# Three phases of a transformer kernel load and split their first weights in the last batch of the phase ahead of them

**Profiler page.** The page is one execution under the profiler, slowest core; times in us unless marked ns, Lnnn a source line. Parts: engine busy times, 40 slices in busy tenths (PEclk is TensorE's granted clock), DMA queues, the critical chain, the costliest instruction groups (busy, mean ns, idle before and its releaser), DMA issues. The chain is left out here.

```text
span 2743.4 us, 45387 instructions
## 1 busy us (share of the span) xinstructions
PE 2523.7 (92%) x13712; PEld 1851.3 (67%) x13712; DVE 1556.1 (57%) x4076; ACT 1264.2 (46%) x2712; POOL 1000.4 (36%) x1233
## 2 busy tenths in 40 slices
PE   7689999769999999999997699999789999999997
PEld 4367676457776767767675456666468888888886
DVE  3268787466666666675665377776454334433442
ACT  1145554248787777877777344444232111111110
POOL 0024444335656566665765134344301001110111
PEclk9889999879999999999999899999889999999999
DMA  9511222143232332323322212212142011101100
GB/s 270 158 51 60 79 74 78 57 122 98 70 93 72 89 97 76 89 69 98 97 69 60 82 46 85 73 61 76 63 135 77 4 46 50 50 10 39 50 35 16
DMA packets 129477, 207.43 MB, mean 76 GB/s; under 512 B 39903, under 2 KB 40672, under 8 KB 129264
## 3 DMA queue, kind: packets, MB, share of 16 engines
q1 hardware_dynamic: 119023, 171.36, 21.8%
q0 software_dynamic: 10240, 33.56, 3.2%
HBM read 115.87 MB, written 38.65 MB: 56 GB/s over the span
## 5 line engine op out<-in xcount | busy, mean ns | idle before, releaser
L1370 DVE CUSTOM_DVE_ANT_0 s_scores<-s_ps_score,s_mask_add 128x512 f32<-128x512 f32 x512 | 334.4, 687 | 278.8 <-PE s_ps_score L1439 275.4
L1254 POOL TENSOR_SCALAR s_probs<-s_probs,s_inv 128x512 f32<-128x512 f32 x512 | 350.0, 697 | 311.6 <-DVE s_inv L1377 310.4
L1297 ACT ACTIVATE s_probs<-s_scores,s_low_score 128x512 f32<-128x512 f32 x512 | 366.1, 717 | 83.8 <-DVE s_low_score L1370 64.8
L1619 ACT ACTIVATE m_hid<-m_ps_hid,m_b 128x512 f32<-128x512 f32 x128 | 88.3, 690 | 573.5 <-PE m_ps_hid L104 536.1
L1306 ACT COPY s_probs_t<-s_ps_turn 128x512 f32<-128x512 f32 x512 | 271.8, 581 | 141.7 <-PE s_ps_turn L1449 141.7
L795 POOL TENSOR_TENSOR x_probs<-x_probs,x_inv 128x308 f32<-128x308 f32 x256 | 195.5, 767 | 351.3 <-DVE x_inv L902 349.6
L1449 PE MATMUL s_ps_turn<-ident,s_probs 128*128 128x128 f32 x2048 | 276.6, 279 | 37.4 <-ACT s_probs_t L1306 37.4
L1449 PEld LDWEIGHTS s_ps_turn<-ident,s_probs 128*128 128x128 f32 x2048 | 236.9, 143 | 109.7 <-issue 58.6
L847 ACT ACTIVATE x_probs<-x_scores 128x308 f32<-128x308 f32 x256 | 118.1, 461 | 354.1 <-DVE x_scores L912 352.9
L1647 DVE CAST m_hh<-m_hid 128x512 fp32r<-128x512 f32 x128 | 54.3, 424 | 372.6 <-ACT m_hid L1619 372.6
L1591 POOL TENSOR_TENSOR m_res<-m_res,m_gated 128x512 f32<-128x512 f32 x32 | 41.5, 1296 | 485.9 <-DVE m_gated L1660 485.4
(11 more groups left out here) (164 smaller groups left out, 5357.9 us busy)
## 6 DMA issues: line engine op xcount, KB each, us to landing
s_stack<-s_high_part SPq DMA_DIRECT2D x512, 64.0 KB, 2.0
x_after_cross<-x_res POOLq DMA_DIRECT2D x64, 256.0 KB, 2.3
norm_x<-x_after_cross SPq DMA_DIRECT2D x16, 1024.0 KB, 8.1
s_stack<-s_with_cos SPq DMA_DIRECT2D x256, 64.0 KB, 2.0
p_w<-L_xcond_adaLN_W SPq DMA_DIRECT2D x9, 1024.0 KB, 14.9
norm_x<-x SPq DMA_DIRECT2D x8, 1024.0 KB, 5.2
x_res<-x SPq DMA_DIRECT2D x8, 1024.0 KB, 5.3
s_res<-x_after_cross SPq DMA_DIRECT2D x8, 1024.0 KB, 6.8
```

Source lines behind the costliest of these rows:

```text
L1254: pool.tensor_scalar(tile, tile, inv[:, n % PR:n % PR + 1], 0.0, ALU.mult, ALU.add).then_inc(probs_done.sem, 1)
L1297: act.activation(probs[:, n % PR, :], scores[:, n % 2, :], ACT.Exp, bias=low_score[:, n % PR:n % PR + 1], scale=-1.0, accum_out=sums[:, n ...
L1370: dve.tensor_tensor_reduce(scores[:, n % 2, :], score_ps[n % 2][:, :], mask_add[:, 2 * half + n % 2, :], 1.0, BIG, ALU.add, ALU.min, low_s ...
```

**Starting point.**

- time, median of 3 runs: 2737.27 us (2728.56 to 2740.75)
- profiled execution, span: 2743.4 us
- PE / DVE / ACT / POOL busy: 92% / 57% / 46% / 36%

**Task.**

```python
def _L0_xcond_ref(x_q, x_kv, t_vec, Wq, bq, Wkv, bkv, Wp, bp, ...):
    xq, xkv = _ada_ln(x_q, t_vec, ...), _ada_ln(x_kv, t_vec, ...)
    q = (xq @ Wq + bq).reshape(B, Lq, nh, dh)          # 16 heads of 32
    ...
    attn = softmax(einsum('bqhd,bkhd->bhqk', q, k) / sqrt(dh))   # 77 keys
    return x_q + (einsum('bhqk,bkhd->bqhd', attn, v) @ Wp + bp)

def _L1_xcond_ref(x, ...):
    x_norm = _ln(x, norm1_w) * (1 + sc_msa) + sh_msa
    q, k, v = split(x_norm @ qkv_W); q, k = rope(q), rope(k)     # 512 keys
    x = x + g_msa * (attn(q, k, v, attn_mask) @ attn_out_W)
    xc = _ln(x, normc_w) * (1 + sc_x) + sh_x
    x = x + g_x * (attn(xc @ cq_W, cond @ ck_W, cond @ cv_W, kv_mask) @ co_W)
    xm = _ln(x, norm2_w) * (1 + sc_mlp) + sh_mlp
    return x + g_mlp * (gelu(xm @ mlp_W1 + mlp_b1) @ mlp_W2 + mlp_b2)
```

**Change tried.** One tensor `weights` of 6 x [128, 4, 512] float32r lives through all phases and holds the weights of each. During the last batch of layer 0's cross phase the query and key columns of `qkv_W` are loaded and split (8 chunks, at steps 2 to 5 and 10 to 13); during the last batch of the self phase `cq_W` and `co_W` (8 chunks, at steps 18 to 21 and 24 to 27); during the last batch of layer 1's cross phase the first quarter of `mlp_W1` (4 chunks, at steps 2 to 5). They are staged in a buffer that the last batch doesn't use, and the following phase waits for them at its first matmul. The self phase still loads its value columns itself. Its mask has another staging place and is converted behind the weights, so ScalarE doesn't wait for it any more. The MLP's wait for its biases moves behind the transposes of its first batch.

```diff
...
+NEXT_WEIGHTS_AT = (2, 3, 4, 5, 10, 11, 12, 13)
...
+def shared_weights(nc, k):
+    ctx, ins = k.shared, k.ins
+    k.w = ctx.enter_context(nc.sbuf_tensor("weights", [P, 6, KC, D], F32R))
+    qkv = ins["L1_xcond_qkv_W"]
+    k.qk_weights = Weights(nc, ctx, "qk", None, KC, weight_chunks(qkv, slice(0, D), k.w[:, 0], k.w[:, 1], -SCALE)
+                           + weight_chunks(qkv, slice(D, 2 * D), k.w[:, 4], k.w[:, 5]))
+    k.x1_weights = Weights(nc, ctx, "x1", None, KC, weight_chunks(ins["L1_xcond_cq_W"], slice(0, D), k.w[:, 0], k.w[:, 1])
+                           + weight_chunks(ins["L1_xcond_co_W"], slice(0, D), k.w[:, 2], k.w[:, 3]))
+    k.up_weights = Weights(nc, ctx, "up", None, KC, weight_chunks(ins["L1_xcond_mlp_W1"], slice(0, D), k.w[:, 4], k.w[:, 5]))
 def cross_phase(nc, k, c, layer, src, dst):
+    if layer == 0:
+        shared_weights(nc, k)
...
-        wqh, wql = sb("wqh", [P, KC, D], F32R), sb("wql", [P, KC, D], F32R)
-        woh, wol = sb("woh", [P, KC, D], F32R), sb("wol", [P, KC, D], F32R)
+        wqh, wql, woh, wol = (k.w[:, n] for n in range(4))
...
-        stage = probs[:, :, :].rearrange("p n t -> p (n t)")[:, 0:2 * KC * D].rearrange("p (c n) -> p c n", n=D)
-        wt = Weights(nc, ctx, f"x{layer}", stage, 2 * KC, weight_chunks(k.ins[wq], slice(0, D), wqh, wql)
-                     + weight_chunks(k.ins[wo], slice(0, D), woh, wol))
+        if layer == 0:
+            stage = probs[:, :, :].rearrange("p n t -> p (n t)")[:, 0:2 * KC * D].rearrange("p (c n) -> p c n", n=D)
+            wt = Weights(nc, ctx, "x0", stage, 2 * KC, weight_chunks(k.ins[wq], slice(0, D), wqh, wql)
+                         + weight_chunks(k.ins[wo], slice(0, D), woh, wol))
+        else:
+            wt = k.x1_weights
+        following = k.qk_weights if layer == 0 else k.up_weights
+        following.stage = queries[0]
...
+                    if not after and n in NEXT_WEIGHTS_AT[:len(following.chunks)]:
+                        next_weights(NEXT_WEIGHTS_AT.index(n))
...
-            wt.load(sp)
             if layer == 0:
+                wt.load(sp)
...
+                    sp.wait_ge(c.scored.sem, c.scored.at(B - 2 + off, STEPS))
+                    following.load(sp, 0, KC)
                 load_vals(b)
+                if b == B - 1:
+                    following.load(sp, KC)
                 load_res(b)
...
+            def weights(i):
+                if layer == 0:
+                    wt.high(act, i * KC, i * KC + KC)
+            schedule(act, weights, score, turn, nothing, query_out, nothing, attend_out, nothing, norm, nothing, nothing,
+                     lambda i: following.high(act, i, i + 1))
...
+NEXT_X1_AT = (18, 19, 20, 21, 24, 25, 26, 27)
...
-        wh, wl = sb("wh", [P, KC, 3 * D], F32R), sb("wl", [P, KC, 3 * D], F32R)
+        wh, wl = [k.w[:, n] for n in (0, 4, 2)], [k.w[:, n] for n in (1, 5, 3)]
...
-        mask_u8 = gated[:, 0, :].bitcast(U8).rearrange("p (t n) -> p t n", t=TT)
+        mask_u8 = probs[:, PR - 1, :].bitcast(U8).rearrange("p (t n) -> p t n", t=TT)
...
-        chunks = [(w_qkv[c * P:(c + 1) * P, j * D:(j + 1) * D], wh[:, c, j * D:(j + 1) * D], wl[:, c, j * D:(j + 1) * D],
-                   -SCALE if j == 0 else 1.0) for j in range(3) for c in range(KC)]
-        wt = Weights(nc, ctx, "s", probs, PR, chunks)
-
-        def schedule(eng, weights, lag, head, tail, attend, att_out, dense_part, dense_out, norm_in, norm, norm_out, qk_split, project, project_out):
+        wt = Weights(nc, ctx, "s", probs, KC, weight_chunks(w_qkv, slice(2 * D, 3 * D), wh[2], wl[2]))
+        following = k.x1_weights
+        following.stage = vals[0]
...
+                        if n in NEXT_X1_AT:
+                            next_weights(NEXT_X1_AT.index(n))
...
-            weights(0, 3 * KC)
+            weights(0, KC)
...
+                if last:
+                    sp.wait_ge(attended.sem, attended.at(B - 2, 2 * NG))
+                    following.load(sp)
                 load_res(b, first)
+            sp.dma_start(rope[:, :, :], k.rope.rearrange("o p n -> p o n")).then_inc(rope_in, 16)
+            wt.load(sp)
             sp.dma_start(mask_u8[:, :, :], k.ins["mask_SxS_bk0"].rearrange("(t p) n -> p t n", p=P)).then_inc(mask_in, 16)
-            wt.load(sp, 0, KC)
-            sp.dma_start(rope[:, :, :], k.rope.rearrange("o p n -> p o n")).then_inc(rope_in, 16)
-            wt.load(sp, KC)
             sp.dma_start(wo[:, :, :], k.ins["L1_xcond_attn_out_W"].rearrange("(k p) n -> p k n", p=P)).then_inc(wo_in, 16)
...
-                    else:
-                        act.wait_ge(mask_done, 1)
...
                 wt.low(dve, first, end)
+                dve.wait_ge(mask_in, 16)
+                dve.tensor_scalar(mask_add[:, :, :], mask_u8[:, :, :], -BIG16, BIG16, ALU.mult, ALU.add).then_inc(mask_done, 1)
                 dve.wait_ge(mask_done, 1)
                 dve.wait_ge(rope_in, 16)
-            dve.wait_ge(mask_in, 16)
-            dve.tensor_scalar(mask_add[:, :, :], mask_u8[:, :, :], -BIG16, BIG16, ALU.mult, ALU.add).then_inc(mask_done, 1)
...
-                    if (kind, i) in (("qk", 0), ("qk", 1), ("value", 0)):
-                        pe.wait_ge(wt.low_done, KC * (1 + i if kind == "qk" else 3))
+                    if (kind, i) in (("qk", 0), ("qk", 1)):
+                        pe.wait_ge(k.qk_weights.low_done, 2 * KC)
+                    if (kind, i) == ("value", 0):
+                        pe.wait_ge(wt.low_done, KC)
...
-        w1h, w1l = sb("w1h", [P, KC, FF], F32R), sb("w1l", [P, KC, FF], F32R)
+        w1 = [(k.w[:, n], k.w[:, n + 1]) for n in (4, 0, 2)] + [(sb("w1h", [P, KC, D], F32R), sb("w1l", [P, KC, D], F32R))]
...
-            weights(0, KC)
...
-            wt.load(sp, 0, KC)
             sp.dma_start(b1[:, :], k.ins["L1_xcond_mlp_b1"].rearrange("(c p) -> p c", p=P), allow_slow_non_contiguous=True).then_inc(b_in, 16)
             sp.dma_start(b2[:, :], k.ins["L1_xcond_mlp_b2"].partition_broadcast(P)).then_inc(b_in, 16)
-            wt.load(sp, KC, 2 * KC)
+            wt.load(sp, 0, KC)
             load_x(1)
-            wt.load(sp, 2 * KC)
+            wt.load(sp, KC)
...
-                wt.high(act, first, end)
                 if first == 0:
                     act.wait_ge(b_in, 32)
+                wt.high(act, first, end)
...
-                    pe.wait_ge(wt.low_done, end_of[f - 1] if f else KC)
+                    if f:
+                        pe.wait_ge(wt.low_done, end_of[f - 1])
+                    else:
+                        pe.wait_ge(k.up_weights.low_done, KC)
...
```

More of the change, by code:

```diff
@@ L108, with __init__ @@
 class Kernel:
-    pass
+    def __init__(self):
+        self.shared = ExitStack()
 def prologue(nc, k):
@@ L646, in cross_phase, with schedule @@
         block = ctx.enter_context(nc.Block())
-        def schedule(eng, weights, score, turn, query, query_out, attend, attend_out, norm_in, norm, project, project_out):
+        def schedule(eng, weights, score, turn, query, query_out, attend, attend_out, norm_in, norm, project, project_out, next_weights):
             def entry(b, par, before, after, after2):
@@ L809, in project_out @@
                 pool.dma_start(row(dst, b)[:, t, :], res[:, t, :]).then_inc(c.stored.sem, 16)
-            schedule(pool, nothing, score, nothing, nothing, nothing, nothing, nothing, norm_in, norm, nothing, project_out)
+            schedule(pool, nothing, score, nothing, nothing, nothing, nothing, nothing, norm_in, norm, nothing, project_out, nothing)
             pool.wait_ge(c.stored.sem, c.stored.at(B - 1 + off, TT))
@@ L859, in attend_out @@
                 act.copy(ah[par][:, g, :], att_ps[:, :]).then_inc(c.att_high.sem, 1)
-            schedule(act, lambda i: wt.high(act, i * KC, i * KC + KC), score, turn, nothing, query_out, nothing, attend_out, nothing, norm, nothing, nothing)
+            def weights(i):
[3 more added lines that the diff above has]
+                     lambda i: following.high(act, i, i + 1))
         @block.vector
@@ L928, in project_out, with weights @@
                 dve.tensor_tensor(gated[:, t % 2, :], out_ps[:, :], gate[:, :], gate_op).then_inc(c.gated.sem, 1)
-            schedule(dve, lambda i: wt.low(dve, i * KC, i * KC + KC), score, nothing, nothing, nothing, nothing, attend_out, norm_in, norm, nothing, project_out)
+            def weights(i):
+                if layer == 0:
+                    wt.low(dve, i * KC, i * KC + KC)
+            schedule(dve, weights, score, nothing, nothing, nothing, nothing, attend_out, norm_in, norm, nothing, project_out,
+                     lambda i: following.low(dve, i, i + 1))
         @block.tensor
@@ L1010, in project @@
                     last.then_inc(c.projected.sem, 1)
-            schedule(pe, weights_ready, score, turn, query, nothing, attend, nothing, nothing, norm, project, nothing)
+            schedule(pe, weights_ready, score, turn, query, nothing, attend, nothing, nothing, norm, project, nothing, nothing)
```

(43 more changed lines are left out.)

**Estimate beforehand.** TensorE was taken to wait at phase changes for the first batch's chain, and in-order engines to bound the last batches. Costs 39 less gains 15 made net 24 us, 2761 us, lowered to 2759, range 2741 to 2775.

**Outcome.** The kernel now needs 1.7% more time.

| | before | after |
|---|---|---|
| time, median | 2733.97 us (2728.56 to 2740.75) | 2779.96 us (2778.81 to 2782.04) |
| ratio | 1 | 1.0169, 95% interval 1.0151 to 1.0188 |
| profiled execution, span | 2743.4 us | 2780.4 us |

The kernel is 46 us slower. The two profiled spans differ by 37 us only: the profiled execution of the kernel before is one of its long ones.

What follows compares the result with a forecast made beforehand.

Steps and rivals of the forecast that it cites:

- The direction: Whole kernel: slower than before, chance 0.66, against 0.22 within half a per cent and 0.12 faster.
- The gain of 15 us at the starts: Starts of three phases: the first batch no longer waits for weights, mask or biases; 5, 2.5 and 7.6 us back.
- the case in which only the gain at the starts remains: Last batches: loads land in time, casts slip into idle time; 15 us gained, 2722 us; chance of faster 0.12.
- Waits of 15, 6 and 6 us for the loads: Last batches: engines stand for late weight loads, 15 us in the self phase, 6 us in each cross phase.
- About 12 us for twenty splits: Last batches: casts add about 4 us in self; cross phases, stall included, about 11 for eight chunks, 9 for four.
- the wait for the cast: Cross phases' last batches: VectorE's low parts, 0.68 us each, wait for ScalarE's 0.61 us cast and cost most of their length.
- The discount for steps bound by TensorE: Last batches: TensorE-bound steps absorb some of the cost, so the likeliest time is 2759 us instead of 2761.

**Why the prediction was wrong.**

The kernel took 2780 us, above the forecast of 2741 to 2775: 46 us more than the 2734 before, where 22 to 24 more were forecast. The direction, the gain and the waits were right; what the splits cost was put too low, at 12 us where they took 16 to 23, and the fall of TensorE's clock was left out.

**The main cause.** In the last batch of each phase ScalarE and VectorE reach the first early weight before its load has landed, and since they run in order all engines stand behind them: 6.3 us in each of the two cross phases and 14.2 in the self phase. A kernel that loaded the weights early but split them at the end of the phase took 2720.2 us, 60 less than the change. The same kernel with these waits kept in the steps took 2751.1: 31 us for waiting alone. The other part is the work: with the splits in later steps, where nothing waits for a load, the kernel took 2740.4 us, 20 above the one with the splits at the end. The 9 us that are left appear only with both together; they are explained in part (the clock, below).

**The gain of 15 us at the starts: right.** First transposes to first weight matmul became shorter by 4.9, 2.2 and 7.6 us, 14.7 together, against 5, 2.5 and 7.6 forecast. With the splits out of the steps the kernel is faster than before, 2720.2 us, ratio 0.9934 (0.9914 to 0.9955); that is 12 to 24 us, and the 14.7 lie in it. The prediction had given 2722 us for the case in which only the gain at the starts remains.

**Waits of 15, 6 and 6 us for the loads: right.** The steps with the first split of a batch are longer by 7.1 us (cross 0), about 14.2 (self, 15.5 less 1.2 for the split itself) and 7.0 (cross 1): 28.4 against 27. In the cross phases nothing is taken off for the split, since the kernel with the waits and no splits there shows 7.0 and 6.9. The cause was right as well. With the self phase's load issued ahead of the last 24 small copies, which SyncE needs 15 us to issue (1461.8 to 1477.2 in the kernel before), and ahead of the time in which SyncE stands before them, its wait was gone and the ratio fell from 1.0169 to 1.0103. The Trainium skill ("DMA: Bandwidth & Descriptors", "Rules for kernel authors") says to issue a DMA early and to wait on its semaphore late; the trace agrees, as the load issued 28 us earlier cost no wait. In the cross phases the first chunk lands behind two megabytes that were issued up to 1 us ahead of it: the queue moved 371 GB/s in that stretch and ScalarE got its chunk at 477.49, 8.2 us after its issue at 469.25. No run moved that load, so for the cross phases this is read from the trace and not shown by an experiment.

**About 12 us for twenty splits: the first step that failed; they cost some 16 to 23.** Subtracting the unchanged steps from the same steps after (start to start of ScalarE's exponentials, us):

| | before | after | beside it |
|---|---|---|---|
| cross 0, the three steps behind the wait, each with a split | 1.54, 1.43, 1.48 | 3.17, 3.12, 3.12 | with waits but no splits 1.60, 1.49, 1.51 |
| cross 0, steps 10 to 13 | 4.24, 1.82, 3.30, 3.29 | 4.84, 3.57, 3.90, 3.89 | |
| self, steps with a split | 2.37 | 3.57 | load early 3.57, late steps 3.56 |

The prediction named the wait for the cast, but its sum holds only about the length of one instruction for each split: 0.5 us in self, 0.6 to 0.75 in the cross phases. A split is a chain over two engines in the middle of a chain over the same two: scores on VectorE, exponential and copy on ScalarE, the cast of 0.6 us behind them, then the low part of 0.69 on VectorE, and only then the next scores. Neither engine can run ahead, so ScalarE's cast and VectorE's wait for it both count: 1.2 us a step in self and 1.65 in the cross phase behind the wait. Summed over the three batches the splits take 8.3 + 10.3 + 4.9 = 23.5 us. That is what is left in each batch of its steps' excess after the wait and the clock, so it holds all that was not measured by itself. In the kernel with the splits in later steps, without the waits, the same twenty lengthened the steps by 15.6 us.

**The clock: the second step that failed, by omission; about 6 us.** TensorE's granted clock was 1.00 through the steps of these batches before. After, TensorE stood for 7.5 us in cross 0 and 16 in self, and the granted clock fell to 0.50, the level of 1.2 GHz, for 18 us behind the wait in cross 0, behind it in self (0.54 in 1487:1493) and cross 1 (0.50 in 1961:1973) too, and twice more in self. What TensorE bounds then grows: the step of cross 0 with the first projection went from 2.44 to 4.22 us and that of cross 1 from 2.68 to 4.37, though no split is in them, and the 32 attention matmuls of self from 1.93 to 3.64. With idle-filling matmuls through the wait of the self phase these took 1.93 us again, and their step 3.70 instead of 5.77 (one execution). So 3.5 us in the cross phases and 2.1 in self are seen; the 6.0 in the sum below put self at 2.5. Waits are not the only cause of the falls: with the self phase's load early and no wait the clock was 0.50 in 1501:1507, and with neither waits nor splits in the steps 0.51 in 1466:1472. The Trainium skill ("TensorE: Matmul & The Clock Gate", "Part 1: The HAM clock gate") states that an activity gate sets the clock by how busy TensorE has been recently, and that this gate has two states, 1.2 and 2.4 GHz. For the two states the trace agrees, with 0.50 and 1.00 in windows that lie on one side of a change.

Waits 28.4, splits 23.5 and clock 6.0 make 57.9 us in the steps; the ends of the phases give 2.8 back, and 55.1 are lost where 39 were forecast. Less the 14.7 won it is 40.4. The rest up to the measured 46 is put down to the spread of the kernel before (2728.6 to 2740.8 us), whose profiled execution, from which the rows were read, is one of the long ones. That part wasn't looked into.

**The discount for steps bound by TensorE: right in kind, and outweighed.** The forecast was lowered from 2761 to 2759 us since such steps would absorb some of the cost. Three steps of 3.3 to 4.2 us in cross 0, in which TensorE has projections to do, did grow by only 0.6 us for a split, where a step of 1.8 us grew by 1.75. But at half clock the same kind of step adds 1.7 to 1.8 us without any split, and that outweighed it.

**What to carry to other kernels.**

Work moved out of a phase's start is only hidden if it lands where its engines are idle; between the steps of a tight chain of two in-order engines, a high and low split costs its cast and its low part one after the other, about 1.2 us for 0.6 + 0.7 us of work. Read in the trace when the consumer will reach the new wait and when the issuing queue will reach the new load: a queue that is 15 us behind with small copies makes "the last batch" too late, and one load moved ahead of them won 15 to 18 us. The idle time of the output projections at the end of the same phase took all twenty splits at no cost that shows, and made the change 0.66% faster than before instead of 1.69% slower.

**What the runs showed of the hardware that was not expected.**

- Behind a wait of 14 us TensorE goes on at a granted clock of 0.50, and the step behind the wait takes 5.77 us where it takes 3.70 with TensorE kept busy. The clock can fall again after it has risen (1.00 in 1493:1499, 0.53 in 1499:1505 of the kernel after), without another wait of this kind. What lets it fall there is not shown.
- The same code can run at either level: the output projection at the end of layer 0's cross phase had a granted clock of 0.57 to 0.79 for 18 us in the kernel after and 1.00 in the kernel that differs from it only by matmuls added in the self phase, and the way to the next transposes took 36.0 and 32.2 us. A stretch of one execution can thus be 4 us off.
- A float32 matmul of 128x128 by 128x512 with the identity took 0.86 us a piece in a row at full clock (25 in 21.62 us). The trace has two records for each of them (50 for 25), of 0.59 us each, and they overlap, so that a record's time is no measure of the spacing here.
